# Shared units of a mixture of experts: the second layer in float32 instead of three float16 passes

### What does this kernel compute?

```python
# x: 32 x 256 x 256, cond: 32 x 256
x = x + rnn(x, cond)        # h' = tanh(x_t Wx + h Wh), 256 steps
x = x + spiking(x, cond)    # u = a (u - s) + (1 - a) (x_t W + s V); s = u > 1, 256 steps
x = x + moe(x, cond)
x = x + state_space(x)      # convolution of 32 taps, projections, a scan

def moe(x, t):              # D = 256
    shared = 0
    for e in range(2):      # width 512
        h = silu(x @ s_w1[e].T) * (x @ s_w3[e].T)
        shared = shared + h @ s_w2[e].T
    shared = shared / 2
    gates = top2(sigmoid([x, t] @ W_router.T) + bias)
    routed = 0
    for e in range(8):      # width 256
        h = gelu(x @ r_w1[e].T)
        routed = routed + h @ r_w2[e].T * gates[:, e]
    return (shared + routed) / 4
```

### Which lines change?

For the shared units the last layer is no longer split. Its weights are loaded by a DMA of their own into `shared_last` in float32, and `hid` in float32 is the moving operand: a part has two matmuls instead of six. `hid_hi` and `hid_lo` are made for the routed units only. A factor of 1/64 in the gating is left out, as the float32 weights are not scaled by 64. The tables that place taps and casts count the split only where it is made.

```diff
-SHARED_COLS, ROUTED_COLS = 3 * UNIT_COLS, 2 * UNIT_COLS
+SHARED_COLS, ROUTED_COLS = 2 * UNIT_COLS, 2 * UNIT_COLS
...
+def halved_at(table, g):
+    return [n for n in units_at(table, g) if n % UNITS >= SHARED_UNITS]
...
# in tap_slots and free_slots
-... + units_at(LOW_AT, g)
+... + halved_at(LOW_AT, g)
-... for u in units_at(HIGH_AT, g))
+... for u in halved_at(HIGH_AT, g))
...
+        shared_last = sb("shared_last", [P, SHARED_UNITS * UNIT_COLS])
...
+        def wait_hid(engine, n):
+            m = n - HIDS
+            if m >= 0 and is_shared(m):
+                engine.wait_ge(summed, m + 1)
+            elif m >= 0:
+                engine.wait_ge(hid_lo_done, routed_before(m) + 1)
...
+                if j == LAST_LAYERS_BEFORE:
+                    sp.dma_start(shared_last[:], last_w).then_inc(last_loaded, 16)
...
             def output_part(n, mt):
                 c, m = divmod(n, UNITS)
-                base = unit_at(n) + (2 if m < SHARED_UNITS else 1) * UNIT_COLS
+                base = unit_at(n) + UNIT_COLS
                 if mt == 0:
-                    weights(c, base + UNIT_COLS)
-                    pe.wait_ge(hid_lo_done, n + 1)
+                    if is_shared(n):
+                        if n == 0:
+                            pe.wait_ge(last_loaded, 16)
+                        pe.wait_ge(evacuated, shared_before(n) + 1)
+                    else:
+                        weights(c, base + UNIT_COLS)
+                        pe.wait_ge(hid_lo_done, routed_before(n) + 1)
...
-                last = products(ps_y[:, mt, tokens], [
-                    (w_split[a][:, base + f * D + mt * P:base + f * D + (mt + 1) * P], split[b][:, f, tokens])
-                    for f in range(2) for a, b in PASSES], first=m == 0 and mt == 0)
+                if is_shared(n):
+                    at = m * UNIT_COLS + mt * P
+                    last = products(ps_y[:, mt, tokens], [
+                        (shared_last[:, at + f * D:at + f * D + P], hid[n % HIDS][:, f, tokens]) for f in range(2)], first=m == 0 and mt == 0)
+                else:
+                    last = products(ps_y[:, mt, tokens], [
+                        (w_split[a][:, base + f * D + mt * P:base + f * D + (mt + 1) * P], split[b][:, f, tokens])
+                        for f in range(2) for a, b in PASSES], first=False)
...
# ScalarE: gelu of a routed unit
-                        wait(act, hid_lo_done, n - HIDS + 1)
+                        wait_hid(act, n)
...
-                for n in units_at(HIGH_AT, g):
-                    if is_shared(n):
-                        act.wait_ge(evacuated, shared_before(n) + 1)
-                    else:
-                        act.wait_ge(gated, routed_before(n) + 1)
+                for n in halved_at(HIGH_AT, g):
+                    act.wait_ge(gated, routed_before(n) + 1)
...
# VectorE: gating of a shared unit
-                        wait(dve, hid_lo_done, n - HIDS + 1)
+                        wait_hid(dve, n)
...
-                for n in units_at(LOW_AT, g):
-                    dve.wait_ge(hid_hi_done, n + 1)
+                for n in halved_at(LOW_AT, g):
+                    dve.wait_ge(hid_hi_done, routed_before(n) + 1)
```

More of the change, by code:

```diff
@@ L68 @@
 PIECES_FROM, PIECE_RATE = 6, 5
-REST_BEFORE, X_REST_BEFORE = 3, 4
+REST_BEFORE, X_REST_BEFORE, LAST_LAYERS_BEFORE = 3, 4, 5
 W_SPIKE_AT = (4, 5, 7)
@@ L231, in tap_slots @@
                 late = sum(336 if n < UNITS * (CHUNKS - 1) else 187 for _, n, _ in moe_at(g)) or 600
-                wide = [n for n in units_at(W1_AT, g - 2) + units_at(HIDDEN_AT, g - 2) if n % UNITS < SHARED_UNITS] + units_at(LOW_AT, g)
+                wide = [n for n in units_at(W1_AT, g - 2) + units_at(HIDDEN_AT, g - 2) if n % UNITS < SHARED_UNITS] + halved_at(LOW_AT, g)
                 busy = sum(69 + 2 * CHUNK_TOKENS[n // UNITS] * 25 // 24 for n in wide)
@@ L250, in free_slots @@
     while len(slots) < n:
-        copies = sum(CHUNK_TOKENS[u // UNITS] * 2 for u in units_at(W1_AT, g - 1)) + sum(CHUNK_TOKENS[u // UNITS] * 2 + 45 for u in units_at(HIGH_AT, g))
+        copies = sum(CHUNK_TOKENS[u // UNITS] * 2 for u in units_at(W1_AT, g - 1)) + sum(CHUNK_TOKENS[u // UNITS] * 2 + 45 for u in halved_at(HIGH_AT, g))
         if copies * 5 // 6 + 50 * (copies > 0) + cost <= ACT_ROOM or g >= last:
@@ L286, in wait, with build @@
         engine.wait_ge(sem, value)
-def build(nc: bass.Bass, x_t: bass.AP, logs_w: bass.AP, small_w: bass.AP, big_w: bass.AP, out_t: bass.AP, gates_dram: bass.AP):
+def build(nc: bass.Bass, x_t: bass.AP, logs_w: bass.AP, small_w: bass.AP, big_w: bass.AP, last_w: bass.AP, out_t: bass.AP, gates_dram: bass.AP):
     with ExitStack() as ctx:
@@ L396, in build @@
         stage_loaded = [sem(f"stage_loaded{j}") for j in range(STAGE_BUFS)]
-        stage_hi, stage_lo = sem("stage_hi"), sem("stage_lo")
+        stage_hi, stage_lo, last_loaded = sem("stage_hi"), sem("stage_lo"), sem("last_loaded")
         stage_lo_pool, stage_scaled = sem("stage_lo_pool"), sem("stage_scaled")
@@ L1065, in _ @@
                         dve.wait_ge(silu_done, shared_before(n) + 1)
-                        wait(dve, hid_lo_done, n - HIDS + 1)
+                        wait_hid(dve, n)
                         tokens = slice(0, CHUNK_TOKENS[n // UNITS])
-                        nc.vector.scalar_tensor_tensor(hid[n % HIDS][:, :, tokens], act_g[n % 2][:, :, tokens], 0.5 * H_SCALE / (N_SHARED * LAYER * W_SCALE * W_SCALE),
+                        nc.vector.scalar_tensor_tensor(hid[n % HIDS][:, :, tokens], act_g[n % 2][:, :, tokens], 0.5 * H_SCALE / (N_SHARED * LAYER * W_SCALE),
                                                        ps_hid[bank_of(n, 1)][:, :, tokens], ALU.mult, ALU.mult).then_inc(evacuated, 1)
-                for n in units_at(LOW_AT, g):
-                    dve.wait_ge(hid_hi_done, n + 1)
+                for n in halved_at(LOW_AT, g):
+                    dve.wait_ge(hid_hi_done, routed_before(n) + 1)
                     tokens = slice(0, CHUNK_TOKENS[n // UNITS])
@@ L1249 @@
     }
-    units = []
+    units, last_layers = [], []
     for m in range(SHARED_UNITS):
@@ L1253 @@
         ff = slice(half * 2 * P, (half + 1) * 2 * P)
-        units += [rows(a["L2_cond_s_w1"][e].T[:, ff]), rows(a["L2_cond_s_w3"][e].T[:, ff]), rows(a["L2_cond_s_w2"][e].T[ff])]
+        units += [rows(a["L2_cond_s_w1"][e].T[:, ff]), rows(a["L2_cond_s_w3"][e].T[:, ff])]
+        last_layers.append(rows(a["L2_cond_s_w2"][e].T[ff]))
     for e in range(N_ROUTED):
         units += [rows(a["L2_cond_r_w1"][e].T), rows(a["L2_cond_r_w2"][e].T)]
-    big = np.ascontiguousarray(np.concatenate(units, 1))
+    big, last_layers = np.ascontiguousarray(np.concatenate(units, 1)), np.ascontiguousarray(np.concatenate(last_layers, 1))
     logs = np.ascontiguousarray(np.stack([a["L3_cond_A_log"], a["L3_cond_dt_log"]], 1))
@@ L1265 @@
         small = np.ascontiguousarray(np.concatenate([parts[n] for n, _ in _SMALL], 1))
-        maps.append({"x_t": x, "logs_w": logs, "small_w": small, "big_w": big})
+        maps.append({"x_t": x, "logs_w": logs, "small_w": small, "big_w": big, "last_w": last_layers})
     nc = bacc.Bacc("TRN2", target_bir_lowering=False, num_devices=CORES)
```

### What did one profiled run look like?

The page is one execution under the profiler, slowest core; times in us unless marked ns, Lnnn a source line. Parts: engine busy times, 40 slices in busy tenths (PEclk is TensorE's granted clock), DMA queues, the critical chain, the costliest instruction groups (busy, mean ns, idle before and its releaser), DMA issues.

```text
span 386.8 us, 22308 instructions; the slowest of 8 cores (382.5 to 386.8 us)
## 1 busy us (share of the span) xinstructions
PE 349.1 (90%) x8918; PEld 332.8 (86%) x8918; DVE 306.2 (79%) x1778; ACT 212.7 (55%) x993; POOL 218.5 (56%) x409
## 2 busy tenths in 40 slices
PE   0679988999999999999999988899999998979896
PEld 0567877999999999999999888889899996979785
DVE  1568698769556899975578799999788989998884
ACT  4355566534665355456553754556555563775915
POOL 1666647812542276438733686668545664896750
PEclk9999999999999999999999999999999999998999
DMA  4997400001100100020002000020001000110003
GB/s 100 264 318 249 158 5 31 7 3 27 38 4 3 59 4 4 6 59 4 4 3 59 4 3 5 3 59 3 3 5 59 4 4 5 56 31 3 3 2 108
DMA packets 6822, 17.12 MB, mean 44 GB/s; under 512 B 1728, under 2 KB 3008, under 8 KB 6720
## 3 DMA queue, kind: packets, MB, share of 16 engines
q1 hardware_dynamic: 6544, 15.44, 13.4%
q10 hardware_dynamic: 144, 0.27, 0.2%
q0 software_dynamic: 32, 0.00, 0.0%
HBM read 14.62 MB, written 1.08 MB: 41 GB/s over the span
## 4 chain that ended last, share of the span: by engine, by line
PE 65%; DVE 22%; issue 5%; DMA 4%; ACT 2%; SPq 0%; DVEq 0%; ACTq 0%
PE rnn_bank L532 20%; PE hid_bank L532 19%; PE spike_bank L532 14%; PE y_bank L532 13%; DVE dve_bank L976 4%; DVE hid_lo L1073 4%; DMA rows<-big_w 3%; DVE dve_bank L1010 2%; DMA small<-small_w 1%; DVE h_split L1019 1%; DVE w_split L1044 1%; DVE minus_kept L1024 1%; DVE spikes L1013 1%; DVE conv L976 1%; DVE act_g L1053 1%
## 5 line engine op out<-in xcount | busy, mean ns | idle before, releaser
L532 PE MATMUL rnn_bank<-h_split,wh_split 128*128 128x40 f16 (+3 forms) x3060 | 132.0, 182 | 16.3 <-DVE h_split L1019 10.4
L532 PEld LDWEIGHTS rnn_bank<-h_split,wh_split 128*128 128x128 f16 x3060 | 110.1, 98 | 26.1 <-DVE h_split L1019 15.0
L532 PE MATMUL hid_bank<-stream_split,w_split 128*128 128x128 f16 (+1 forms) x1728 | 119.8, 214 | 2.4 <-DVE act_g L1053 2.4
L777 ACT ACTIVATE h_split<-rnn_bank 128x8 f16<-128x8 f32 x255 | 45.1, 177 | 137.1 <-PE rnn_bank L532 135.6
L532 PEld LDWEIGHTS hid_bank<-stream_split,w_split 128*128 128x128 f16 x1728 | 92.7, 98 | 2.7 <-DVE act_g L1053 2.5
L532 PE MATMUL spike_bank<-spikes,v_split 128*128 128x40 f16 (+3 forms) x2040 | 92.0, 180 | 2.6 <-DVE spikes L1013 1.5
L532 PE MATMUL y_bank<-hid_hi,w_split 128*128 128x128 f16 (+1 forms) x864 | 90.6, 214 | 1.6 <-DVE hid_lo L1073 0.8
L1010 DVE TENSOR_TENSOR dve_bank<-spike_bank,minus_kept 128x8 f32<-128x8 f32 x256 | 43.5, 170 | 53.5 <-PE spike_bank L532 51.0
L1190 POOL TENSOR_TENSOR hid<-hid,gates_all 128x256 f32<-128x256 f32 (+1 forms) x72 | 59.6, 830 | 37.1 <-ACT hid L807 22.6
L1201 POOL TENSOR_TENSOR tap_sum<-tap_sum,tap_product 128x128 f32<-128x128 f32 (+2 forms) x114 | 64.8, 580 | 26.4 <-ACT tap_product L830 26.2
L532 PE MATMUL y_bank<-hid_lo,w_split 128*128 128x128 f16 (+1 forms) x432 | 74.5, 214 | 0.0
(11 more groups left out here) (146 smaller groups left out, 437.1 us busy)
## 6 DMA issues: line engine op xcount, KB each, us to landing
rows<-big_w SPq DMA_DIRECT2D x14, 512.0 KB, 10.4
gates_all<-gates_scratch SPq DMA_DIRECT2D x7, 512.0 KB, 4.1
stream<-x_t SPq DMA_DIRECT2D x1, 896.0 KB, 16.5
small<-small_w SPq DMA_DIRECT2D x1, 772.0 KB, 6.1
small<-small_w SPq DMA_DIRECT2D x1, 571.0 KB, 13.1
gates_all<-gates_scratch SPq DMA_DIRECT2D x2, 256.0 KB, 3.3
out_t<-stream SPq DMA_DIRECT2D x2, 256.0 KB, 2.5
small<-small_w SPq DMA_DIRECT2D x1, 384.0 KB, 5.4
```

The costliest lines, as they stand in the source:

```text
L532: last = nc.tensor.matmul(out, w, v, start=first and j == 0, stop=j == len(pairs) - 1, skip_group_check=True)
L777: nc.scalar.activation(h_split[0][:, :, step(g + 1)], at, ACT.Tanh, scale=1.0 / W_SCALE).then_inc(h_hi_done, 1)
```

### How fast was the old version?

| | |
|---|---|
| time, median of 3 runs | 388.8 us (388.39 to 388.9) |
| the profiled execution's own time | 388.83 us |
| its span, slowest of 8 cores (382.5 to 386.8) | 386.8 us |
| TensorE matmul busy | 349.1 us (90%) |
| TensorE weight load busy | 332.8 us (86%) |
| VectorE busy | 306.2 us (79%) |
| ScalarE busy | 212.7 us (55%) |
| GpSimd busy | 218.5 us (56%) |
| chain that ended last | PE 65%, DVE 22%, issue 5%, DMA 4%, ACT 2% |

### What did the forecast say?

The prediction took TensorE to bound the kernel from about 80 us on: 56 x 0.30 + 16 x 0.41 = 23 us more matmul time, 15 of it lasting, gave 404 us, range 396 to 411.

### What happened to the run time?

Slower: a run takes 1.8% more time than it did.

The kernel takes 395.99 us (median of 4 runs, 394.46 to 396.45) where it took 388.85 before, a ratio of 1.0178 with a 95% interval of 1.0148 to 1.0207. All ratios here leave out the executions in which the cores of one die show a lower granted clock and the time is some 2 to 5% longer. A time "on the scale of 388.85" is a ratio, against runs of the kernel before made beside it, times 388.85 us.

A forecast was written before the change was run, and what follows sets the result against it.

The forecast's parts named there:

- the pace: From about 80 us on TensorE sets the pace and the chain of waits runs straight through its matmuls.
- what limits a float32 matmul here: In the shared units' output parts, weight loads limit float32 matmuls; time hardly follows columns: 0.64 us at 128, 0.59 at 64.
- the size of that price: A shared unit's output part costs TensorE 0.30 us more at 128 columns, 0.41 more at 64: 23 us in all.
- how much of it lasts, and where: Of the 23 us added on TensorE, 15 us last; the rest goes around 200 to 280 us and in the last two chunks.
- the relief: 36 subtractions of VectorE (0.37 us each on the chain) and as many ScalarE casts go; gives nothing where TensorE is full.
- idle time swallows most of the cost between 200 and 280 us: Around 200 to 280 us, TensorE's idle 3.4 us per 40 swallows most of the added 2.4 us per chunk.
- 2 to 3 us back to the last two chunks: In the last two chunks, where VectorE is on the chain, some 2 to 3 us come back.
- the other side: Mid-stream, float32 weight loads hide behind matmuls, a part costs about 0.1 us more, VectorE's relief outweighs it: 386 us; faster 0.06.

### Why the direction was right and the size wrong

**The cause.** The change makes the kernel slower because an output part of a shared unit costs TensorE more as two float32 matmuls than as six float16 ones, in a kernel whose pace TensorE sets for most of its time. TensorE's matmul time rose from 349.1 to 362.6 us, and 7 us of these 13.5 show in the time (388.85 to 395.99 us). With one of the two float32 matmuls left out and all else of the change kept, the matmul time is 347.2 us and the time 0.25% under that of the kernel before (interval 0.05 to 0.44%). The other parts of the change (longer-lived buffers, moved tables, a transfer of their own) account for less, some 2 us or a little more: the kernel before without the casts and subtractions, at 350.9 us of matmul time, stands 0.54% lower still. These 2 us, near the edge of the two intervals, lie behind the RNN's last step (68.9 us against 67.1). In the kernel with half of the products ScalarE waits 3.4 us in all there for a `hid` buffer that is now held until its sums are done; that points to the longer-lived buffers, but was not tested.

**Right: the pace.** The prediction said that the chain of waits runs through the matmuls from 80 us on. TensorE is busy for all 40 us from 160 to 200 us in both kernels. Over the same 75 steps of the RNN, with 16 output parts of shared units, it is busy for 88.4 of 89.1 us before and 90.9 of 91.3 after: the stretch grows by 2.2 us with 2.5 us of matmul time.

**Right as far as shown: what limits a float32 matmul here.** It said that the weight loads and not the columns set its price. In the changed kernel eight recorded matmuls take 0.97 us at 128 columns and 0.92 at 64, about 0.12 us each, so at these widths the columns hardly count. Float16 matmuls, each with its load, take 0.029 us at 64 columns (twelve in 0.35 us) and 0.026 at 40 (twelve in 0.31). That the weight loads are what holds the float32 ones at 0.12 us is the likely reading; no run changed a load alone. The page "TensorE: Matmul & The Clock Gate" of the Trainium skill, section "Weight-path perf modes", states that the fast weight load is on for 128 weights unless the type is FP32, and loads in four parallel chunks. The trace is in line with that, with 0.12 us against 0.026, though it does not single out the load.

**Wrong: the size of that price, the step that failed.** The prediction took 0.64 us for two float32 matmuls of 128 columns from the end of the kernel, 0.30 more than a float16 part, and 0.59 us for 64 columns, 0.41 more: 23 us in sum. The changed kernel shows 0.49 to 0.53 us and 0.46 to 0.48: some 0.18 x 56 + 0.30 x 16 = 15 us, and 13.5 us by TensorE's busy time. The 0.64 held a wait that the middle of the stream does not have, and the 0.59 was read just ahead of such a wait too. At the end of the kernel products with 128 partitions of weights stand between ones with 64, and TensorE pays about 0.19 us at each change. With the three products of 128 partitions put one behind the other, their weight loads start 0.49 and 0.45 us apart instead of 0.64, and ahead of the next change they are 0.65 apart again. The page "TensorEngine Tiling (Array Packing)" of the Trainium skill, section Key Properties, states that "Changing tiling mode (not just tile) drains the TensorE"; the trace is in line with that, with 0.19 us, if a product of 64 partitions runs in a mode of its own, which no row shows.

The price could have been read before. The profile before has two other rows of float32 matmuls, the taps folded into the last projection and two products of 64 partitions in a row:

```profile
L645 PE MATMUL hid_bank<-stream,folded 128*128 128x192 f32 x44 | 7.4, 328 | 0.4 <-DVE stream L1082 0.4
```

```profile
377.19 0.52 PEld L532 LDWEIGHTS rnn_bank<-rows,w_out_dt 64*128 64x128 f32 x4
377.63 0.52 PEld L532 LDWEIGHTS spike_bank<-rows,w_out_dt 64*128 64x128 f32 x4
378.27 0.52 PEld L532 LDWEIGHTS y_bank<-stream,small 128*128 128x128 f32 x4
```

The 44 recorded matmuls with the folded taps run without a change between them: 7.4 us by 44 is 0.168 us each at 192 columns, so at 128 columns one costs no more than 0.168, and about 0.112 if columns set the time. Two such matmuls, four records, lie between 0.45 and 0.67 us, and the weight loads 0.44 us apart where the partitions stay at 64, and 0.64 where they change, point to the lower end. The prediction used the upper end as if it were undisturbed.

**Half right: how much of it lasts, and where.** The prediction let 15 of 23 us last, so it took off 8 us; the runs took off 6.6 (13.5 less the 6.9 us that 0.0178 of 388.85 makes). At the right price, 8 us off would have given 394.3 us and its share of 65% 397.6; the kernel took 395.99. So the total that goes was near, and the price carries the miss. But it was near in part by luck, as it goes elsewhere than the prediction had it. Over the whole kernel TensorE idled less after the change (us; idle is the span less the matmul time):

| kernel | matmul | idle | ratio of the times |
|---|---|---|---|
| before | 349.1 | 37.7 | 1 |
| changed | 362.6 | 31.8 | 1.0178 |
| changed, casts and subtractions put back | 363.0 | 33.2 | 1.0195 |
| before, casts and subtractions taken away alone | 350.9 | 34.5 | 0.9921 |
| changed, half of the float32 products | 347.2 | 38.8 | 0.9975 |

With the casts and subtractions put back, TensorE has 13.9 us more matmul time than before and 4.5 us less idle time: the longer parts stand where TensorE had waited. Where that is, the lengths of five stretches show (us, medians of the eight cores). Each holds the same steps and parts in all kernels; they end at the 91st, 166th, 226th and last of the 255 copies that ScalarE makes of the RNN's state, and at the end of the span. In the middle three the cores of an execution agree within 0.6 us; in the first they spread over as much as 4.3 us and in the last over 2.2.

| stretch | shared parts | before | changed | changed, casts and subtractions put back | before, these taken away alone | changed, half of the products |
|---|---|---|---|---|---|---|
| first | 16 | 111.3 | 112.2 | 112.7 | 110.0 | 110.2 |
| second | 16 | 89.1 | 91.3 | 91.2 | 89.0 | 88.6 |
| third | 16 | 82.8 | 82.1 | 84.3 | 81.5 | 81.3 |
| fourth | 8 | 35.2 | 36.6 | 36.2 | 36.0 | 35.8 |
| last | 16 | 66.2 | 70.5 | 69.8 | 67.1 | 68.9 |

The prediction said that the relief gives back nothing where TensorE is full. It gives nothing in the second stretch, where the longer parts cost 2.2 us, and nothing in the fourth, where they cost 1.4. It said that idle time swallows most of the cost between 200 and 280 us. In the third stretch, about 202 to 284 us, all of the cost goes, but more by the relief (84.3 to 82.1 us) than by idle time: without the relief 1.5 us last of 2.6 us of added matmul time. It gave 2 to 3 us back to the last two chunks, and that missed. In the last stretch, which holds their shared parts, the relief gives nothing back (70.5 us with it, 69.8 without), and the change costs about 4 us. On the slowest core 3.4 us of matmul time are added there, and TensorE idles for 9.8 us before and after; as 2.7 of the 4.2 us stay with half of the products, the matmul time is not all of it. The first stretch is too uneven to divide.

**Not what happened: the other side.** The strongest way to a faster kernel was a part only about 0.1 us dearer, with the relief outweighing it. A part is 0.15 to 0.19 us dearer at 128 columns, nearer to that than to the 0.30 of the forecast; but the relief that could be had, 3 us alone, is under half of the 7.6 us that the change costs without it (1.95%).

### What carries over to other kernels?

Take the price of a matmul from rows with the same neighbours: the same number of weight partitions before and behind it, in a run as long as the one planned; a spacing read where 64 and 128 partitions alternate holds a wait that belongs to the change and not to the matmul. In float32 at 64 to 128 columns count the recorded matmuls, four for two at about 0.12 us each, not the columns: three float16 passes of 128 columns are cheaper for TensorE (0.34 us against 0.5), though they ask VectorE and ScalarE for the split. And where TensorE's work is filler between steps of a recurrence, test how much of an added cost shows; here it was about half, in both directions (13.5 us added gave 6.9, 15.4 us taken away gave 7.9). Compare stretches that hold the same work, from one step of the recurrence to another, rather than windows at fixed times: they showed to 0.1 us where the cost was paid and where it was swallowed.

### What did the hardware show that was not expected?

A change between 64 and 128 partitions of float32 weights costs about 0.19 us on TensorE (weight loads 0.64 to 0.65 us apart instead of 0.45), whichever way it goes. And float32 matmuls with a weight load each take about 0.12 us for each recorded one, nearly the same at 64 and at 128 columns (0.115 and 0.121), four times the 0.029 us at which float16 matmuls of 64 columns follow each other with their loads.
